# Layer-0 edge sums with one part per tile, and receiver terms fetched for four nodes per index

### What is the reference?

```python
# layer 0, per edge e (C = 64 channels)
m0e = tpw[:, 0] * x0 * sh0 + tpw[:, 3] * einsum('ecx,ex->ec', x1, sh1) * inv3
m1e = tpw[:, 1] * x0 * sh1 + tpw[:, 2] * x1 * sh0          # three planes
msg0, msg1 = segment_sum(m0e, rcv), segment_sum(m1e, rcv)
# ... then per node: A = msg @ W_lin, a polynomial with Wc, @ WB, + h @ Wsc, a norm
# layer 1, twice
feat = (h @ W).reshape(n, H, F)                             # H = 4, F = 64
el, er = sum(feat * al, -1), sum(feat * ar, -1)
e = leaky_relu(el[src] + er[dst], 0.2)
ex = exp(e - segment_max(e, dst)[dst])
out = elu(segment_sum(feat[src] * (ex / segment_sum(ex, dst)[dst]), dst) + b)
```

### What does the change do?

Layer 0: VectorE adds the two parts for all four tiles; TensorE adds up one part per tile; `tmp` has two buffers instead of four. Update's weights are loaded in the stitch. For layer 1's second attention layer, the receiver terms are written for four nodes per index into `er_quads` (zeroed during layer 0), at the first edge of the four; they are read block by block, and VectorE spreads them with 16 scans a block and picks each edge's node with `which`. The first attention layer keeps the old way.

```diff
 def layer0_edges(nc, q):
-    BOTH = 3
-        parts = sb(c, "parts", [P, 8, 4, 4, C])
-        msg, tmp = parts[:, 0:4, :, :, :], parts[:, 4:8, :, :, :]
+        parts = sb(c, "parts", [P, 6, 4, 4, C])
+        msg, tmp = parts[:, 0:4, :, :, :], parts[:, 4:6, :, :, :]
...
+                        if k == 3:
+                            eng.dma_start(blank[i, :, :], q.zeros[:, :]).then_inc(s_zq, 16)
...
                     for j in range(4):
-                        parted = [msg[:, k % 4, j, :, :]] if j < BOTH else [msg[:, k % 4, j, :, :], tmp[:, k % 4, j, :, :]]
-                        for y in parted:
-                            ins = eng.matmul(po[:, j, :], sel[:, k % 4, j, :], y.rearrange("p a c -> p (a c)"), start=y is parted[0], stop=y is parted[-1])
+                        ins = eng.matmul(po[:, j, :], sel[:, k % 4, j, :], msg[:, k % 4, j, :, :].rearrange("p a c -> p (a c)"), start=True, stop=True)
...
-                    m = msg[:, k % 4, 0:BOTH, :, :]
-                    eng.tensor_tensor(m, m, tmp[:, k % 4, 0:BOTH, :, :], ALU.add).then_inc(s_msg.sem, 1)
+                    m = msg[:, k % 4, :, :, :]
+                    eng.tensor_tensor(m, m, tmp[:, k % 2, :, :, :], ALU.add).then_inc(s_msg.sem, 1)
...
-                        eng.wait_ge(s_sum.sem, s_sum.at(i, k - 4))
+                        eng.wait_ge(s_msg.sem, s_msg.at(i, k - 2))
                         own(eng.tensor_tensor(y[:, :, 1:4, :], x1, bc(w[:, :, 2, :], 2, [P, 4, 3, C]), ALU.mult))
...
+                        eng.wait_ge(s_sum.sem, s_sum.at(i, k - 4))
                         eng.wait_ge(dv.sem, dv.at(i, k2))
 def stitch(nc, q):            # the 22 loads and 2 memsets below left layer0_update
...
+                eng.wait_ge(s_wz, 1)
+                for h in range(2):
+                    for n in range(2):
+                        eng.dma_start(wl[half(h), n, :], a[f"L0_gnn_W_lin{n}"]).then_inc(s_w, 16)
...
+                eng.wait_ge(s_w, 16 * 22)
 def gat_output(nc, q, n):     # n == 1
...
+                    def again(g):
+                        eng.wait_ge(s_er[g % 2], 16 * times(g, 2))
+                        m = held_by(g)
+                        eng.dma_start(erq[0:m, g, :], by_quad(g)).then_inc(s_erq[g % 2], 16)
...
                 def scatter(g):
-                    eng.wait_ge(s_f, g + 1)
-                    for i, t in enumerate(tiles_of(g)):
-                        eng.indirect_dma_start(out=q.er_start, out_offset=col(q.first_idx, t), in_=f[g % F][:, i, FR:GR],
-                                               in_offset=None, bounds_check=EP - 1, oob_is_err=False).then_inc(s_sc[g % F], 16)
+                    m = held_by(g)
+                    eng.wait_ge(s_erq[g % 2], 16 * times(g, 2))
+                    eng.indirect_dma_start(out=q.er_quads, out_offset=bass.IndirectOffsetOnAxis(ap=quad_first[0:m, g:g + 1], axis=0), in_=erq[0:m, g, :],
+                                           in_offset=None, bounds_check=EP - 1, oob_is_err=False).then_inc(s_sc, 16)
 def gat_edges(nc, q, n):      # quads_ = n == 2
...
+                def receivers(s, p):
+                    eng.dma_start(starts[:, p, :, :], starts_v[:, bass.ds(s * SBT, SBT), :]).then_inc(s_start[p].sem, 16)
...
                     k_same = own(eng.tensor_copy(same[:, 0:m], q.samep[:, here]))
+                    if quads_ and t0 == 0:
+                        eng.wait_ge(s_start[p].sem, placed)
+                        eng.nop(nofuse=True)
+                        for j in range(QN):
+                            for h in range(H):
+                                k_s = own(eng.tensor_tensor_scan(spread[:, j, h, :], alike[:, bass.ds(first, SBT)], starts[:, p, :, j * H + h], last[:, j, h:h + 1], ALU.mult, ALU.add))
+                        after(k_s)
+                        k_s = own(eng.tensor_copy(last[:, :, :].unsqueeze(3), spread[:, :, :, SBT - 1:SBT]))
+                        after(k_s)
+                        k_s = own(eng.tensor_tensor(spread[:, :, :, :], spread[:, :, :, :], bc(which[:, :, bass.ds(first, SBT)], 2, [P, QN, H, SBT]), ALU.mult))
+                        after(k_s)
+                        k_s = own(eng.tensor_reduce(now[:, :, :], spread[:, :, :, :].rearrange("p j h t -> p h t j"), X, ALU.add))
+                        after(k_s)
...
-                    k_el = own(eng.tensor_tensor(x, rows[:, t0:t1, D:FR].rearrange("p t h -> p h t"), held[:, :, here], ALU.add))
+                    k_el = own(eng.tensor_tensor(x, rows[:, t0:t1, D:FR].rearrange("p t h -> p h t"), now[:, :, t0:t1] if quads_ else held[:, :, here], ALU.add))
```

More of the change, by code:

```diff
@@ L33 @@
 SPARE = 4
+QN = 4
 BIG = 1.0e30
@@ L118, in program @@
         q.er_start = dram("er_start", (EP, H))
+        q.er_quads = dram("er_quads", (EP, QN * H))
+        q.quad_d = dram("quad_first", (P, P // QN), I32)
         q.behind_d = dram("behind", (1 + P * P,))
@@ L124, in program @@
         q.samep = sb(top, "samep", [P, CH])
-        q.chunk_node, q.chunk_at, q.chunk_head, q.chunk_fix = (sb(top, "chunk_" + n, [P, 1], I32) for n in ("node", "at", "head", "fix"))
+        q.chunk_node, q.chunk_at, q.chunk_head, q.chunk_fix, q.chunk_quad = (sb(top, "chunk_" + n, [P, 1], I32) for n in ("node", "at", "head", "fix", "quad"))
         q.chunk_link = sb(top, "chunk_link", [P, H])
@@ L134, in program @@
         q.stat = sb(top, "stat", [P, 4])
+        kept = top.enter_context(ExitStack())
+        q.wl = sb(kept, "wl", [P, 2, C])
+        q.wbd, q.wsd = (sb(kept, n, [P, 2, P]) for n in ("wbd", "wsd"))
+        q.wc, q.gmm = sb(kept, "wc", [P, 9]), sb(kept, "gmm", [P, 3])
         with ExitStack() as c:
@@ L143, in program @@
             q.upto = sb(c, "upto", [P, P])
+            q.zeros = sb(c, "zeros", [P, SBT * QN * H])
             structure(nc, q)
@@ L154, in program @@
             layer0_norm_and_gat_nodes(nc, q)
+        kept.close()
         for n in (1, 2):
@@ L389, in segments @@
                         eng.tensor_copy(q.chunk_node[:, :], c0[:, 0:1])
+                        eng.tensor_scalar(q.chunk_quad[:, :], c0[:, 0:1], 2, None, ALU.logical_shift_right)
                         eng.memset(q.samep[:, CE:], 0.0)
@@ L491, in node_edges @@
         cum, cut, cnt, beg, non = (sb(c, n, [P, P]) for n in ("cum_e", "cut_e", "cnt_e", "beg_e", "non_e"))
+        qc = sb(c, "qc", [P, P // QN])
+        qi = sb(c, "qi", [P, P // QN], I32)
         tr = pb(c, "tr", [P, 3, 512])[:, :, 0:P]
         line = lambda o: q.behind_d[o:o + P * P].rearrange("(t e) -> t e", e=P)
-        s_cut, s_cutT, s_cum, s_out, s_in, s_made, s_T = (q.sem("ne_" + n) for n in ("cut", "cutT", "cum", "out", "in", "made", "T"))
+        s_cut, s_cutT, s_cum, s_out, s_in, s_made, s_T, s_qi, s_qd = (q.sem("ne_" + n) for n in ("cut", "cutT", "cum", "out", "in", "made", "T", "qi", "qd"))
         dv = Count(q.sem("ne_dv"))
@@ L500, in _ @@
                 eng.memset(non[:, :], 0.0)
+                eng.memset(q.zeros[:, :], 0.0)
                 eng.wait_ge(s_cutT, 1)
@@ L505, in _ @@
                 n = dv.up(eng.tensor_tensor(cnt[:, :], cum[:, :], beg[:, :], ALU.subtract))
+                k_q = dv.up(eng.tensor_tensor(qc[:, :], cum[:, QN - 1::QN], beg[:, 0::QN], ALU.subtract))
+                eng.wait_ge(dv.sem, k_q)
+                k_q = dv.up(eng.tensor_scalar(qc[:, :], qc[:, :], 0.0, SKIP, ALU.is_equal, ALU.mult))
+                eng.wait_ge(dv.sem, k_q)
+                eng.tensor_tensor(qi[:, :], qc[:, :], beg[:, 0::QN], ALU.add).then_inc(s_qi, 1)
                 eng.wait_ge(dv.sem, n)
@@ L537, in _ @@
                 eng.dma_start(beg[:, :], line(0)).then_inc(s_in, 16)
+                eng.wait_ge(s_qi, 1)
+                eng.dma_start(q.quad_d, qi[:, :]).then_inc(s_qd, 16)
+                eng.wait_ge(s_qd, 16)
 def layer0_edges(nc, q):
@@ L568, in layer0_edges @@
         po = pb(c, "po", [P, 4, D])
-        s_wz, s_w, s_m4, s_bh = (q.sem("l0_" + n) for n in ("wz", "w", "m4", "bh"))
+        s_wz, s_w, s_m4, s_bh, s_zq = (q.sem("l0_" + n) for n in ("wz", "w", "m4", "bh", "zq"))
+        blank = q.er_quads.rearrange("(p s r) c -> s p (r c)", p=P, r=SBT)
         s_at = [Signal(q.sem(f"at{m}"), inc=16, ahead=1) for m in range(2)]
@@ L655, in _ @@
                     eng.wait_ge(s_at[m].sem, 16 * (SB + 1))
+                eng.wait_ge(s_zq, 16 * SB)
             @block.gpsimd
@@ L826, in body @@
                         w = pt[k % 2][:, :, :].rearrange("p t (a c) -> p t a c", c=C)
-                        y = tmp[:, b, :, :, :]
+                        y = tmp[:, k % 2, :, :, :]
                         qd = gb[:, g, :, 4, :]
-                        both = parts[:, b:b + 5:4, :, 0, :].rearrange("p s t c -> p t s c")
+                        both = parts[:, b:5 + k % 2:4 + k % 2 - b, :, 0, :].rearrange("p s t c -> p t s c")
                         if k % 2 == 1:
@@ L866, in stitch @@
         s_tl, s_hd, s_fix, s_in, s_tev, s_out, s_fin = (q.sem("s0_" + n) for n in ("tl", "hd", "fix", "in", "tev", "out", "fin"))
```

(119 more changed lines are left out.)

11 lines of the change are left out of this document (4 added, 7 removed).

### What does the profiler show before the change?

The page is one execution under the profiler, slowest core; times in us unless marked ns, Lnnn a source line. Parts: engine busy times, 40 slices in busy tenths (PEclk is TensorE's granted clock), DMA queues, the critical chain, the costliest instruction groups (busy, mean ns, idle before and its releaser), DMA issues. The chain is left out here.

```text
span 8510.4 us, 62295 instructions
## 1 busy us (share of the span) xinstructions
PE 2588.3 (30%) x11329; PEld 1766.9 (21%) x11329; DVE 5380.2 (63%) x9193; ACT 2168.8 (25%) x5055; POOL 5267.6 (62%) x5323
## 2 busy tenths in 40 slices
PE   4677877777777676000000000004100000000000
PEld 4354544454444455000000000003100000000000
DVE  7577777777777667456555655664456555555657
ACT  3466666666666542000000000001000000000001
POOL 4566666566666545666666666647756666666664
PEclk8788888888988888555555555557555555555555
DMA  7455555555555448556555655543556555555656
GB/s 234 139 160 161 168 157 154 157 163 159 163 163 164 143 134 210 169 179 192 184 180 183 187 185 180 188 153 91 151 172 192 180 187 181 186 183 181 190 181 212
DMA packets 821678, 1467.60 MB, mean 172 GB/s; under 512 B 215769, under 2 KB 552286, under 8 KB 821084
## 3 DMA queue, kind: packets, MB, share of 16 engines
q0 software_dynamic: 250192, 671.13, 29.7%
q1 hardware_dynamic: 571404, 795.57, 27.5%
HBM read 754.20 MB, written 713.36 MB: 172 GB/s over the span
## 5 line engine op out<-in xcount | busy, mean ns | idle before, releaser
L1782 POOL DMA_INDIRECT gb_g<-table,ix_g x3126 | 2963.7, 948 | 1558.6 <-issue 938.1
L665 POOL DMA_INDIRECT gb<-table,ix x1563 | 1671.8, 1070 | 1000.2 <-DMA ix<-in_src_cols 518.8
L1888 DVE SCALAR_TENSOR_TENSOR gb_g<-gb_g,same_g,wv 128x256 f32<-128x256 f32 x3024 | 1449.5, 479 | 1308.3 <-DVE gb_g L1888 549.7
L1050 PE MATMUL pm<-ident,tl 128*4 128x128 f32 x2 | 0.7, 371 | 4688.8 <-DMA tl<-sums 4688.8
L698 PE MATMUL po<-parts,sel 128*128 128x256 f32 x3930 | 1138.3, 445 | 622.0 <-ACT ost L764 498.8
L1815 ACT ACTIVATE ww<-ee 128x132 f32<-128x132 f32 (+3 forms) x102 | 28.5, 280 | 4195.9 <-issue 2327.6
L698 PEld LDWEIGHTS po<-parts,sel 128*128 128x128 f32 x3930 | 836.7, 222 | 892.7 <-issue 613.7
L1050 PEld LDWEIGHTS pm<-ident,tl 128*4 128x4 f32 x2 | 0.2, 81 | 4689.6 <-DMA tl<-sums 4689.6
L1876 DVE TENSOR_TENSOR wv<-gb_g,ww 128x1024 f32<-128x1024 f32 x782 | 955.0, 1221 | 0.0
L837 DVE TENSOR_TENSOR pt<-gb,pt 128x256 f32<-128x256 f32 x392 | 167.1, 426 | 679.6 <-ACT pt L758 476.1
L764 ACT ACTIVATE ost<-po 128x1024 f32<-128x1024 f32 x393 | 405.8, 1033 | 457.2 <-remote 333.8
(11 more groups left out here) (291 smaller groups left out, 4172.0 us busy)
## 6 DMA issues: line engine op xcount, KB each, us to landing
sums<-gb_g SPq DMA_DIRECT2D x780, 528.0 KB
sums<-ost SPq DMA_DIRECT2D x393, 512.0 KB
gb_g<-table,ix_g POOLq DMA_INDIRECT x3126
gb<-table,ix POOLq DMA_INDIRECT x1563
table<-f SPq DMA_DIRECT2D x48, 520.0 KB
x<-in_x SPq DMA_DIRECT2D x50, 256.0 KB
at<-in_rbf SPq DMA_DIRECT2D x100, 128.0 KB
hT_d<-hT SPq DMA_DIRECT2D x49, 256.0 KB
```

The lines of the kernel that those rows point to most:

```text
L665: eng.indirect_dma_start(out=gb[:, g, j, 0:4, :].rearrange("p a c -> p (a c)"), out_offset=None, in_=q.table0[:, :], in_offset=bass.Indire ...
L1782: eng.indirect_dma_start(out=gb[:, p, j, 0:FR], out_offset=None, in_=q.table1[:, :], in_offset=bass.IndirectOffsetOnAxis(ap=ix[:, p, j:j + ...
L1888: ins = eng.scalar_tensor_tensor(rows[:, t0 + t, 0:D], row, same[:, t:t + 1], wv[k % 2][:, j, :], ALU.mult, ALU.add)
```

### How long did it take before?

| What | Value |
| --- | --- |
| the profiled execution's own time | 8512.11 us |
| its span in the trace | 8510.4 us |
| VectorE (DVE) busy | 5380.2 us, 63% |
| GpSimd (POOL) busy | 5267.6 us, 62% |
| TensorE (PE) busy | 2588.3 us, 30% |
| ScalarE (ACT) busy | 2168.8 us, 25% |
| mean granted TensorE clock | 0.655 of full speed |
| layer 0 edges, first reduction to last | 259.7 to 2924.6 us |
| update: first row gather, first transpose | 2973.6 us, 2989.5 us |
| first output stage, first gather to last scatter | 5712.8 to 6005.0 us |
| second edge stage, first to last row gather | 6010.5 to 8268.3 us |

### Faster or slower?

The kernel now needs 0.94% more time.

The changed kernel takes 8566.27 us (median of ten runs, 8533.01 to 8635.12) against 8483.17 us for the kernel before on the same chip: a ratio of 1.0094, 95% interval 1.0067 to 1.0122. It is slower by 0.9%, about 83 us. On another chip the same two kernels gave 1.0051 (1.0026 to 1.0077).

The account below looks back on a forecast made before the run. VectorE, slowed by gaps, was taken to set the second edge stage's pace, with GpSimd waiting for it. The terms summed as 8500 - 30 - 8 - 120 + 200 = 8542 us, slower, range 8390 to 8690.

Parts of the forecast that it names:

- this balance: Layer 1: 120 us saved in the first output stage stands against 200 us lost in the second edge stage.
- the three savings: Layer 0's edge loop 30 us, update's weights loaded in the stitch 8 us, first output stage 120 us.
- The rival: Second edge stage: new work fills VectorE's gaps, about 19 us a block; kernel about 8340 us; faster given 0.31.
- The spread: Second edge stage, 49 blocks: VectorE's new work near 6 us each, 294 us if all exposed; 200 us counted as loss.
- The output stage: Layer 1's first, 295 us: 25 scatters instead of 98, GpSimd's requests and chain need about 175 us; 120 us saved.
- Update's weights: Loading in the stitch removes most of the 16 us between first row gather and first transpose: 8 us saved.
- Layer 0: Edge loop: eight matmul passes for ten save TensorE 0.45 to 0.9 us a step; VectorE's addition grows 0.3; 30 us gained.

### Why was the prediction right, and which terms were mis-sized?

The main cause, as the runs show it: spreading the receiver terms on VectorE, the engine that sets the pace of the second edge stage, cost more than the fewer scatters saved. The stage became 107 us longer from first to last row gather (2257.8 to 2364.8 us), or 93 us longer with VectorE's work behind the last gather (2342.3 to 2435.1 us); the output stage became 77 us shorter. With the spread left out the kernel was 0.8% faster than before (ratio 0.9921, 0.9888 to 0.9953), and the stage, with the work behind it, was 97 to 107 us shorter than in three kernels that had the spread, with other sums in layer 0, on the same chip. Layer 0's exchange of TensorE's passes for a wider addition brought no gain on top.

The forecast, 8542 us and slower, rested on this balance, and the balance held. That the number came so near to the measured 8566 us is luck: the loss in the second edge stage was counted some 100 us too high, and the three savings, 158 us together, 100 to 130 us too high. The rival, that the new work would fill VectorE's gaps, came true in part: VectorE's work per block grew by 5.0 us, and its idle time fell by 2.9 us. The terms, one by one:

- **The spread: 294 us of work, 200 us counted, 93 to 107 us measured.** The direction and the mechanism held: VectorE did not wait for gathered rows, GpSimd waited for VectorE. The work itself was also about right: 16 scans in 3.03 us, a copy of 0.17 us and two operations of 0.70 us are 4.6 us of the 6 us forecast. The step that was mis-sized is how much of it is exposed. A block went from 46.7 to 48.76 us, 2.1 us: VectorE's busy time in it rose from 26.6 to 31.6 us, and its idle time fell from 20.1 to 17.2 us (569.5 and 430 us of 1000 before, 647.7 and 352 after). Why the gaps became fewer was not tried.
- **The output stage: 120 us counted, 77 us measured** (292.2 to 215.1 us). The term was sized by GpSimd's 123 requests and a chain of 5.8 us per group of 512 nodes, 175 us in all; it had no wait of GpSimd for memory. But the terms of four nodes have to be written, read back and only then scattered by GpSimd, in its one line of work: it waited 45.8 us for them.
- **Update's weights: 8 us counted, nothing gained.** Transposes wait less at the start, 9.5 us after the first gather instead of 15.9, but the stage to the last transpose took 173.4 us instead of 171.0, and the stitch before it 51.3 us instead of 49.0. The saved wait came back further down the chain: the first product with the node features started 34.7 us after the first gather instead of 31.7, and 34.8 to 35.0 us after it in the other runs with the weights moved. What holds it there stays open.
- **Layer 0: a gain of 30 us counted, none measured.** Alone, the new sums gave a ratio of 1.0021 (0.9996 to 1.0045), a loss of 18 us or nothing. Two steps failed. First, VectorE's idle time (260 us in 1000) was taken for room that the wider addition could use; with TensorE's work held at ten passes, the wider addition cost 0.5%, about 45 of its 392 x 0.27 = 105 us. Second, two passes fewer are at least 0.45 us a step, 176 us, but with the narrow addition (a quarter of the second parts left out) they gained 0.35%, about 30 us. Both figures are good to 30 or 40 us, and with eight passes the wide addition showed no cost in the stage of single executions (2734.4 us with it, 2773.5 us with the narrow one). The granted clock took back part of TensorE's saving: it fell from 0.88 to 0.83, and a pass took 471 ns instead of 452. Putting the passes back raised the clock to 0.85 and did not make the kernel faster, so the clock alone is not shown to be the cause.

What stays open: the kernel without the spread is 1.3 to 1.7% faster than the changed one, about 110 to 150 us by ratios from different chips, while its second edge stage and the work behind it account for some 100 us. Layer 0's part is not sized: it is 43.9 of the 64.6 us in the first pair of profiles and 18 us or nothing when its sums ran alone, since that stage moves by tens of microseconds from one execution to the next.

### What carries over to other kernels?

Work that is moved off one engine should go to one that waits for others; look which of the two waits at the buffer between them, not which has the lower busy share. A saving of requests is worth what the requests' engine saves, less every new wait in that engine's own queue, such as a round trip through memory. An engine that starts a stage sooner gains nothing if the next step of the chain starts no sooner.

### What did the runs show of the hardware?

VectorE's dependent instructions run at two paces in the second edge stage. The first fence is the kernel before, four row additions of a fast phase in one line and three of a slow phase; the second is the kernel after, the head of a block.

```profile
6659.99 2.02 DVE L1888 SCALAR_TENSOR_TENSOR gb_g<-gb_g,same_g,wv 128x256 f32<-128x256 f32 x4
...
6700.70 0.48 DVE L1888 SCALAR_TENSOR_TENSOR gb_g<-gb_g,same_g,wv 128x256 f32<-128x256 f32 x1 [2.19 <-remote]
6702.10 0.48 DVE L1888 SCALAR_TENSOR_TENSOR gb_g<-gb_g,same_g,wv 128x256 f32<-128x256 f32 x1 [0.92 <-DVE gb_g L1888]
6703.51 0.48 DVE L1888 SCALAR_TENSOR_TENSOR gb_g<-gb_g,same_g,wv 128x256 f32<-128x256 f32 x1 [0.93 <-DVE gb_g L1888]
```

```profile
6625.66 3.03 DVE L1933 TENSOR_TENSOR_SCAN spread<-alike,last,starts 128x32 f32<-128x32 f32 x16
6632.17 0.17 DVE L1935 COPY last<-spread 128x16 f32<-128x16 f32 x1 [3.48 <-issue]
6633.65 0.70 DVE L1937 TENSOR_TENSOR spread<-spread,which 128x512 f32<-128x512 f32 x1 [1.31 <-issue]
6634.97 0.70 DVE L1939 TENSOR_REDUCE scratch<-spread 128x128 f32<-128x512 f32 x1 [0.61 <-DVE spread L1937]
6637.26 0.17 DVE L1942 COPY ee<-mm 128x4 f32<-128x4 f32 x1 [1.59 <-issue]
```

A row addition of 0.48 us follows the last one after 1.40 us in the slow phase, and after 0.51 us in the fast one (four in 2.02 us). In the cycle before, GpSimd resumes its gathers at 6660.84 us and the slow pace begins at 6690.90 us; the last slow phase ended at 6656.91 us, 10 us after GpSimd's stop. In the cycle after, GpSimd resumes at 6606.93 us, the first slow instruction is the copy at 6632.17 us, and the pace is fast again from 6651.75 us, 5 us after the stop. So the slow pace covers most of every other block and the head of the next one before, and the head of each block after. What causes it was not tried.

TensorE's granted clock in the layer-0 loop was 0.88 and 0.86 with ten passes and the narrow addition, 0.85 with ten and the wide one, and 0.82 to 0.83 with eight. It is 0.50 throughout the edge stages, which have no matmul. The Trainium skill says in "TensorE: Matmul & The Clock Gate", Part 1, that the half rate is the default and that activity releases it; the trace agrees, with 0.50 where TensorE idles and less time at the full rate as passes are taken away.
